# Chunk loop of a cross-attention kernel: the copy of weighted values ahead of the exponentials, keys evacuated ahead of adding values, rescaling between two copies of probabilities

### Which function is being tuned?

```python
q = (tgt @ Wq_w.T + Wq_b).reshape(b, sq, NUM_HEADS, HEAD_DIM)
kv = (mem @ Wkv_w.T + Wkv_b).reshape(b, sk, 2, NUM_HEADS, HEAD_DIM)
k, v = (kv[:, :, 0], kv[:, :, 1])
scores = jnp.einsum('bthd,bshd->bhts', q, k * scale)
scores = scores + attn_bias[:, None, None, :]
pad = jnp.where(memory_key_padding_mask, 0.0, -jnp.inf).astype(scores.dtype)
scores = scores + pad[:, None, None, :]
attn = jax.nn.softmax(scores, axis=-1)
ctx = jnp.einsum('bhts,bshd->bthd', attn, v)
out = ctx.reshape(b, sq, EMBED_DIM) @ out_w.T + out_b
...
x = x + cross_attention(layernorm(x), ctx_1024, ...)
x = x + self_attention(layernorm(x), ...)
x = x + experts(layernorm(x), ...)
```

### What was edited?

ScalarE's `turned_out`, the copy of the weighted values, moves from between the second and third quarter of the exponentials to ahead of the first. On VectorE `k_evacuate` moves ahead of `add_values`, and `rescale` moves from ahead of the first copy of turned probabilities to between the second and third.

```diff
             def softmax_chunk(t, before):
+                if before:
+                    turned_out(t)
                 exponents(t, 0)
                 exponents(t, 1)
-                if before:
-                    turned_out(t)
                 rescaling(t)
                 exponents(t, 2)
                 exponents(t, 3)
...
                 moved_maxima(t, nm)
+                k_evacuate(t + 1)
                 if before is not None:
                     add_values(before, t)
-                k_evacuate(t + 1)
-                rescale(t, running(state, t))
                 turned_probs(t, 0)
                 if at_end:
                     dve.wait_ge(total_ok, t)
                     dve.wait_ge(summed, t)
                     reciprocals(0, 2)
                 turned_probs(t, 1)
+                rescale(t, running(state, t))
                 if at_end:
                     attended(0)
                 turned_probs(t, 2)
```

### Where does the old version spend its time?

How to read it: one execution, slowest core, us unless ns; L and a number is a source line. 1 busy time by engine, 2 the same in 40 slices (tenths; PEclk the granted TensorE clock), 3 DMA queues, 4 the chain that set the end, 5 groups by cost and what they waited for, 6 DMA issues and landing times.

```text
span 466.7 us, 9798 instructions
## 1 busy us (share of the span) xinstructions
PE 437.8 (94%) x3401; PEld 364.8 (78%) x3401; DVE 369.1 (79%) x508; ACT 295.9 (63%) x614; POOL 87.9 (19%) x100
## 2 busy tenths in 40 slices
PE   1889999999998999989998999999999999999994
PEld 1878888888887779868876787877878787878794
DVE  6787777777778885759877999898989898998863
ACT  1436666666665743557323887777787878777752
POOL 6310000000000022000014150504132140505002
PEclk9999999999999999999989999999999999999998
DMA  7991000000000742520000199999999989899002
GB/s 254 312 335 35 24 23 23 23 23 23 23 23 2 255 151 91 187 84 5 1 0 0 28 391 386 386 387 387 385 352 330 349 314 364 295 377 307 4 1 90
DMA packets 43538, 82.02 MB, mean 176 GB/s; under 512 B 3065, under 2 KB 4217, under 8 KB 43513
## 3 DMA queue, kind: packets, MB, share of 16 engines
q1 hardware_dynamic: 39320, 75.85, 45.8%
q10 hardware_dynamic: 4192, 5.83, 3.8%
HBM read 80.58 MB, written 1.10 MB: 175 GB/s over the span
## 4 chain that ended last, share of the span: by engine, by line
PE 74%; DVE 10%; ACT 8%; DMA 3%; issue 2%; POOL 2%; DVEq 0%; SPq 0%; ACTq 0%; POOLq 0%
PE po L1530 18%; PE pk L1530 11%; PE pv L1530 10%; PE pv L1206 6%; ACT big_a L466 6%; PE ps L1222 5%; PE ps L1284 3%; PE pv L1222 3%; PE po L1556 3%; DVE mc L843 3%; PE ps L1277 2%; DMA rows<-kb 2%; PE po L1305 1%; PE pk L1222 1%; PE po L1222 1%
## 5 line engine op out<-in xcount | busy, mean ns | idle before, releaser
L1141 DVE TENSOR_TENSOR w_lo<-att_w,w_hi 128x2048 fp32r<-128x2048 f32 x60 | 137.8, 2306 | 21.6 <-ACT w_hi L660 21.6
L660 ACT CAST w_hi<-att_w 128x2048 fp32r<-128x2048 f32 x60 | 114.9, 1916 | 15.6 <-PE po L1530 15.6
L466 ACT ACTIVATE big_a<-ps,negm 128x128 f32<-128x128 f32 x176 | 62.3, 407 | 21.0 <-DVE negm L846 21.0
L1530 PE MATMUL po<-w_hi,ht_hi 128*128 128x512 f32 (+1 forms) x128 | 50.4, 394 | 0.0
L1530 PE MATMUL po<-w_hi,ht_lo 128*128 128x512 f32 (+1 forms) x128 | 48.8, 381 | 0.0
L1530 PE MATMUL po<-w_lo,ht_hi 128*128 128x512 f32 (+1 forms) x128 | 48.5, 379 | 0.0
L466 ACT ACTIVATION_READ_ACCUMULATOR big_a<-ps,negm 128x1 f32 x176 | 43.5, 247 | 0.0
L1196 PE MATMUL pk<-ctx_s,att_w 128*128 128x128 f32 x352 | 42.1, 278 | 1.2 <-DMA ctx_s<-in_ctx_t 1.2
L1196 PEld LDWEIGHTS pk<-ctx_s,att_w 128*128 128x128 f32 x352 | 40.2, 192 | 3.3 <-issue 1.8
L843 DVE TENSOR_REDUCE mc<-ps 128x8 f32<-128x1024 f32 x22 | 26.8, 1220 | 12.7 <-PE ps L1277 12.4
L401 POOL COPY q_now<-qk 128x512 f32 x10 | 7.5, 748 | 115.0 <-PE ps L1277 115.0
(11 more groups left out here) (312 smaller groups left out, 1020.5 us busy)
## 6 DMA issues: line engine op xcount, KB each, us to landing
att_w<-in_w SPq DMA_DIRECT2D x64, 1024.0 KB, 6.6
ctx_s<-in_ctx_t SPq DMA_DIRECT2D x11, 256.0 KB, 2.6
x_s<-in_x SPq DMA_DIRECT2D x4, 256.0 KB, 3.6
att_w<-in_wq SPq DMA_DIRECT2D x1, 1024.0 KB, 8.2
att_w<-in_wk SPq DMA_DIRECT2D x1, 1024.0 KB, 10.9
att_w<-in_wv SPq DMA_DIRECT2D x1, 1024.0 KB, 7.3
att_w<-in_sv ACTq DMA_DIRECT2D x1, 1024.0 KB, 8.1
att_w<-in_wo ACTq DMA_DIRECT2D x1, 1024.0 KB, 9.0
```

Of the source, the lines that this page charges most:

```text
L466: ins = a.activation(big_a[:, h], ps[:, c, g * P:(g + 1) * P], ACT.Exp, bias=negm[:, h:h + 1], accum_out=sums[:, h:h + 1])
L660: a.copy(w_hi[:, i % SLOTS], att_w[:, i]).then_inc(hi_ok, 1)
L1141: v.tensor_tensor(w_lo[:, i % SLOTS], att_w[:, i], w_hi[:, i % SLOTS], ALU.subtract).then_inc(lo_ok, 1)
L1530: ins = mm(dst, l, r, start=start and i == 0, stop=i == len(terms) - 1, skip_group_check=True)
```

### What were the times without the change?

| what | value |
|---|---|
| time, median of 3 runs | 470.92 us (470.38 to 471.32) |
| the profiled execution: its own time | 468.51 us |
| the profiled execution: its span | 466.7 us |
| busy: TensorE (PE) | 437.8 us, 94% |
| busy: VectorE (DVE) | 369.1 us, 79% |
| busy: ScalarE (ACT) | 295.9 us, 63% |
| granted clock of TensorE, mean | 0.994 of full |
| one step of the chunk loop (L1305, 108.17 to 119.77) | 11.60 us |
| DVE add to `state` (L872), keys (L799), rescaling (L860) of one step start at | 108.97, 109.57, 110.17 |
| the matmul that opens the next scores (L1272) starts at | 113.42 |

### What was predicted before the run?

The prediction took TensorE to set the chunk loop's 11.60 us period; 3.8 us over eight chunks plus about 0.6 us in the last looped one gave 4.4 us, so 466.5 us, range 465.6 to 468.4.

### Faster or slower?

The edit saved 0.84% of the run time.

The changed kernel takes 466.92 us as the median of 10 runs (463.83 to 467.95), the kernel before 470.61 us (468.59 to 471.32) beside it. The ratio is 0.9916, with a 95% interval of 0.9897 to 0.9935, so it is faster by 3.1 to 4.8 us.

The account below looks back on a forecast made before the run.

Parts of the forecast that it names:

- The size of the gain per step: Chunk loop, TensorE: transposes of values follow the keys' matmuls at once, gaining 0.48 us in each of eight chunks, 3.8 us.
- That the copy is free at the head of the step: ScalarE, chunk loop: copy starts at about 104.19, holds ScalarE until some 104.67; exponentials wait for maxima until 104.74 anyway.
- That the multiply by alpha costs nothing between the copies: VectorE, chunk loop: the 0.6 us multiply moves the third copy to about 111.9 to 112.6, still ahead of ScalarE's.
- The prediction's worst case: Chunk loop: multiply delays third copy a full 0.6 us to 113.55; scores 0.2 us later in nine chunks, 472.7 us.
- The last looped step: Last looped chunk, VectorE sets the scores' start: earlier keys shorten its chain, about 0.6 us gained instead of 0.48.
- The sum: Chunk loop: eight chunks' 3.8 us and the last looped chunk's 0.6 us together gain 4.4 us.
- a term 0.16 us too large: Last looped chunk: the forecast gain of about 0.6 us from evacuating the keys earlier on VectorE.
- eight that were 0.02 too small: Chunk loop: the forecast gain of 0.48 us in each of eight chunks.
- what follows the loop moves up with it: Behind the chunk loop: what follows, mostly TensorE's chain, moves up with the 4.4 us gain.

### Why was the prediction right, and where it was off?

**The main cause.** TensorE waited in every step of the chunk loop for ScalarE to copy the weighted values of the chunk before, because that copy stood behind eight exponentials. With it moved ahead of them the step fell from 11.60 to 11.10 us, and with that move alone, VectorE's order left as it was, the kernel took 466.03 us against 470.83 (ratio 0.9919, interval 0.9882 to 0.9956), which cannot be told from the whole change (0.9916). With VectorE's reordering alone it took 469.96 us (ratio 0.9993, interval 0.9964 to 1.0022), and its step stayed at 11.60 us. Put later than before, behind the third quarter of the exponentials, the copy made the step 13.12 us.

**The size of the gain per step.** The prediction took 0.48 us a step, more than the 0.28 us of idle time that the trace shows, because matmuls that follow each other overlap their modelled ends, elsewhere by 0.16 to 0.23 us. It measured 0.50 us. The keys' matmuls and the transposes behind them start 3.67 us apart now, 4.12 before, which gives 0.45 us; the transposes themselves give another 0.05, since with their inputs waiting they take 0.36 us until the next matmul starts instead of 0.41. So the overlap behind the keys' matmuls is 0.17 us, within what was forecast, and the 0.05 us was not in the forecast: that 0.48 came so near to 0.50 is in part luck. The overlap also depends on which matmuls follow each other; in the step of before it goes from 0.07 us (values, then keys) to 0.25. The Trainium skill, "Perfetto Trace Analysis", section "Tensor Engine Instruction (MATMUL, LD_WEIGHTS)", says that the end of a matmul in a profile is estimated from the instruction's size and a delay of SBUF, the on-chip memory, and is a model, no measurement. By that rule idle time between matmuls is better read from starts than from ends, and this case's traces agree: 0.28 us by ends, 0.50 us by starts and by the step.

**That the copy is free at the head of the step.** The prediction had it start at 0.07 us after the values' matmuls end and be out of ScalarE's way before the maxima come. It does: the copy starts 0.06 us after their end, and the exponentials start 1.70 us after those matmuls start, before and after. With the copy after the first quarter of exponentials the step was 11.10 us too, and the copy still ended 0.99 us before the transposes. So the gain does not hang on idle time on ScalarE, on which the prediction laid weight.

**That the multiply by alpha costs nothing between the copies.** Right, with little to spare. The third copy was forecast for 111.9 to 112.6 and ran from 111.93 to 112.61, 0.05 us before ScalarE's own copy ended at 112.66. That the figures agree so closely is an accident: this step starts 0.12 us earlier in the later trace (102.92 against 103.04), so on the scale of the forecast the copy ran from 112.05 to 112.73, some 0.15 us later than forecast, and the adding started at 108.84, not at 108.55. ScalarE's copy ended at 112.78 on that scale, where 112.8 was forecast. With VectorE in its old order the room was 0.33 us. So this part of the change uses up slack and buys nothing. The prediction's worst case, a third copy that ends at 113.55, was priced a little low: that is 0.27 us behind ScalarE's copy at 113.28, not 0.2, and nine such steps give 473.3 us, not 472.7.

**The last looped step.** Here a term was near the mark for a wrong reason. The prediction took 0.6 us for it, "instead of 0.48", because VectorE, which decides when this step's scores start, would evacuate the keys early and have one piece less in its back-to-back chain. It left out that this chain begins with the adding, which waits for TensorE's transposes and moves up with them by itself, and that the missing piece does not make the chain shorter. The step gained 0.44 us, and with ScalarE's copy moved alone, keys in their old place, it gained 0.50 (12.55 to 12.05 us). What brings the gain is that adding can start earlier, since TensorE's transposes come earlier. VectorE's new order adds nothing: with it alone the step even took 12.60 us. The timeline of that step in the whole change shows where the 0.6 us went:

```profile
141.12 0.69 DVE L799 TENSOR_TENSOR kt_s<-pk,cols 128x512 f32<-128x512 f32 x1 [0.25 <-PE pk L1196]
142.04 0.69 DVE L872 TENSOR_TENSOR state<-state,po 128x512 f32 x1 [0.23 <-issue]
...
142.06 0.60 PE L1284 MATMUL ps<-ident,big_a 128*128 128x128 f32 x4
...
142.69 0.69 DVE L865 COPY big_b<-ps 128x512 f32<-128x512 f32 x1
...
144.35 0.69 DVE L865 COPY big_b<-ps 128x512 f32<-128x512 f32 x1
145.17 0.69 DVE L860 TENSOR_TENSOR state<-state,alpha 128x512 f32 x1
```

And the same step with ScalarE's copy moved alone:

```profile
141.70 0.69 DVE L872 TENSOR_TENSOR state<-state,po 128x512 f32 x1 [0.80 <-PE po L1305]
142.31 0.68 DVE L799 TENSOR_TENSOR kt_s<-pk,cols 128x512 f32<-128x512 f32 x1
142.91 0.68 DVE L860 TENSOR_TENSOR state<-state,alpha 128x512 f32 x1
143.51 0.69 DVE L865 COPY big_b<-ps 128x512 f32<-128x512 f32 x1
```

Pieces that follow without a wait start 0.60 us apart. With the keys early and the multiply moved back, two pieces, 1.20 us, are gone from in front of the first copy of turned probabilities (L865, at 142.69), yet it starts only 0.78 us earlier: 7.68 us after the step's scores at 135.01, against 8.46 us (143.51 - 135.05) with ScalarE's copy moved alone. It has to wait for TensorE, whose transposes of the probabilities (L1284) end at 142.66. With VectorE's part alone the trace shows this wait too: VectorE is idle for 0.33 us ahead of the first copy, and L1284 is named as the releaser. Behind the second copy the multiply comes back with its own 0.60 us, and starts 0.22 us late (145.17 - 144.35 is 0.82). So 0.78 us are gained ahead of the first copy, 0.02 lost between the first and the second, and 0.82 between the second and the third: the step comes out 0.06 us longer than without VectorE's part.

Why the multiply starts late, and the adding 0.92 us after the keys, is open in part. In VectorE's instruction stream a load of the chunk's place from a table, with the registers made from it, stands ahead of both. In the old order the adding's load was hidden in the wait for the transposes, and the multiply's stood between the keys and the multiply and cost nothing that shows (142.31 to 142.91 is 0.60 us). The gaps appear where only one piece lies between VectorE's last wait on a semaphore and the load; in the old order two lie ahead of the multiply's. That they are the loads' is read from the order of instructions; no run took the loads away.

**The sum.** Forecast 4.4 us in the loop, measured 4.43 (3.99 + 0.44): a term 0.16 us too large and eight that were 0.02 too small each, which cancel by chance. The kernel's median fell by 3.7 us, and the ratio's interval, 3.1 to 4.8 us, holds the 4.4. That what follows the loop moves up with it fits this, but the two profiled executions alone would not show it, for the reasons in the last section.

### What carries over to other kernels?

Where the engine that sets the pace waits briefly in each step for a copy on another engine, look at when that copy's input was ready: if it stands in that engine's order behind work whose inputs come later, it can be moved forward for nothing, and any place that ends before the pace-setter asks will do. Read the worth of such a move from the starts of matmuls, not from the idle time shown. VectorE's new order bought nothing here: in the eight steps it had slack, and in the last one, where it sets the pace, the piece taken out ahead of the copies turned into a wait for TensorE. Before a piece is moved out of a chain, look at what the next one waits for, and whether an address load that stood in the shade of a wait comes to light.

### What did the runs show that was not expected?

**The stretch ahead of the loop's steps varied by 4.6 us.** The first scores inside the steps started at 43.81 us in the profiled execution of the kernel before, and at 45.89 to 48.41 in the profiled executions of the other five kernels. That execution of before, with 468.51 us, was also 2.1 us quicker than its kernel's median (470.61 us), and that of after 0.5 us slower than its own (466.92), so a comparison of these two is unfair to the change by 2.6 us. One part is the first keys' matmuls (L1196). Before, 32 of them:

```profile
15.07 3.81 PE L1196 MATMUL pk<-ctx_s,att_w 128*128 128x128 f32 x32 [1.18 <-DMA ctx_s<-in_ctx_t]
```

and after:

```profile
15.72 5.52 PE L1196 MATMUL pk<-ctx_s,att_w 128*128 128x128 f32 x32 [1.31 <-DMA ctx_s<-in_ctx_t]
```

In the execution after, single ones of these took up to 553 ns where the median of the line is 275 ns, although the granted clock is shown as 1.00 over 14 to 22 us, and TensorE's weight loads waited 1.7 us there for the keys' weights to land (before, 1.4 us). The kernel with VectorE's part alone, whose time is that of before, shows the slow matmuls too (5.65 us), and with ScalarE's copy moved alone all 32 take 275 ns, so they do not come with the faster code. What slows them is open. Another part is the clock: in the two executions with ScalarE's copy moved alone and with it after the first quarter, the granted clock was 0.55 and 0.60 in the two windows from 32 to 36 us, and 0.50 and 0.65 in the two from 34 to 38 us, where the execution of before shows 1.00 from 30 to 46 us. Their first step, from the first scores of all to the next, took 13.90 and 13.98 us, and 12.42 to 12.65 in the other four.

**The clock dipped at another place.** Behind the loop, TensorE's matmuls of the second output projection started 0.23 us apart before and 0.43 us apart after, from 234.28 to 237.77. The windows show the granted clock (columns: window, length, busy time of PE, PEld, DVE, ACT and POOL, then PEclk, DMA share, GB/s). Before:

```profile
235.00:240.00 5.00, 4.50 (x28) 3.75 (x28) 4.00 (x9) 0.58 (x1) 0.55 (x1) 1.00 0.00 0
240.00:248.00 8.00, 7.39 (x37) 5.58 (x36) 5.90 (x20) 3.92 (x8) 0.55 (x1) 0.79 0.00 0
```

After:

```profile
235.00:240.00 5.00, 5.00 (x24) 4.15 (x24) 2.53 (x6) 0.00 (x0) 0.55 (x1) 0.72 0.00 0
240.00:248.00 8.00, 6.14 (x37) 4.48 (x36) 5.88 (x22) 5.02 (x8) 1.19 (x2) 1.00 0.00 0
```

Full is 2.4 GHz, and 0.72 and 0.79 are means over stretches in which part ran at 1.2 GHz. Ahead of the projection the two executions do not differ: in both TensorE had last waited 0.49 us for VectorE, and had been busy for the 4.5 us before that. After, the dip fell on the projection: from its first matmul to the start of its ninth it took 3.49 us instead of 1.95. Before, it fell on filler matmuls (their results go unused) and small ones, next to a wait that took up part of it: from the transposes at 240.03 to those of the gate at 248.34 it took 8.31 us, and after 7.82 (239.52 to 247.34). 1.54 us lost less 0.49 us gained is the 1.05 us by which the stretch behind the loop is longer after. Whether the shifted loop moved the dip or chance did is open.
